# A Mamba scan with its front work in other slots and the engine of five inflow products chosen tile by tile

## The edit

- The inflow of states 8 and 14 is made by VectorE instead of GpSimd in tiles 6 and 7 of each chunk and in all tiles of chunk 7.
- The inflow of state 6 is made by VectorE instead of TensorE in tiles 0, 1 and 2 of chunks 0 to 6. Its row of B is broadcast by one more load a chunk.
- The inflow of state 4 is scaled by ScalarE and transposed, instead of multiplied by the diagonal matrix, in tiles 1 and 2 of chunks 0 to 6.
- Slots of the front work and of the out-projection are others.
- The buffer for the skip product is dropped; it goes through the one of y, later.

```diff
+ALSO_VECTOR = (8, 14)
 BY_POOL = (3, 5, 8, 11, 14, 15)
+LIGHT = (6, 7)
 BY_TENSOR = (0, 1, 4, 6, 9, 10, 13)
 BY_SCALAR = (10, 13)
-BROADCAST = tuple(sorted(BY_VECTOR + BY_POOL))
+SPARED, SPARING = (6,), (0, 1, 2)
+ALSO_SCALAR, SCALING = (4,), (1, 2)
+BROADCAST = tuple(sorted(BY_VECTOR + BY_POOL + SPARED))
+def vector_states(tile):
+    light = tile % JT in LIGHT or tile >= JT * (CHUNKS - 1)
+    if light:
+        return tuple(sorted(BY_VECTOR + ALSO_VECTOR))
+    return tuple(sorted(BY_VECTOR + SPARED)) if tile % JT in SPARING else BY_VECTOR
+def pool_states(tile):
+    return tuple(n for n in BROADCAST if n not in vector_states(tile) and n not in SPARED)
+def tensor_states(tile):
+    return tuple(n for n in BY_TENSOR if n not in vector_states(tile))
+def scaled_states(tile):
+    light = tile >= JT * (CHUNKS - 1)
+    return tuple(sorted(BY_SCALAR + ALSO_SCALAR)) if tile % JT in SCALING and not light else BY_SCALAR
+SCALED = [(tile, n) for tile in range(JT * CHUNKS) for n in scaled_states(tile)]
+def first_by_diag(n, c):
+    return next(j for j in range(JT) if n in tensor_states(JT * c + j) and n not in scaled_states(JT * c + j))
+def made(states_of, tile, n):
+    return sum(len(states_of(before)) for before in range(tile)) + sum(m <= n for m in states_of(tile))
...
-NORM, MEAN, CENTER = (4, 5, 7, 8), (6, 7, 8, 9), 11
-SQUARE, VARIANCE = (12, 14), (13, 14, 15, 17)
-RSTD, NEWTON, SCALE, AFFINE = 20, 23, 24, 26
+NORM, MEAN, CENTER = (6, 7, 8, 9), (8, 9, 10, 11), 13
+SQUARE, VARIANCE = (14, 15), (15, 16, 17, 19)
+RSTD, NEWTON, SCALE, AFFINE = 21, 23, 24, 26
-IN_MM = ((37, 38, 39, 40), (49, 50, 51, 52), (57, 58, 59, 60), (65, 66, 67, 68), (70, 71, 72, 73), (75, 76, 77, 78),
+IN_MM = ((31, 32, 33, 34), (44, 45, 46, 47), (55, 56, 57, 58), (59, 60, 61, 62), (68, 69, 70, 71), (74, 75, 76, 77),
          (81, 82, 83, 84), (87, 88, 89, 90))
-TAP3, CONV, TANH, SILU = 4, 7, 7, 9
+TAP3, CONV, TANH, SILU = 3, 5, 6, 8
-OUT_MM = ((None, None, None, None, None, None, None, 13), (17, 17, 18, 18, 20, 20, 21, 23),
-          (29, 30, 31, 31, 32, 34, 35, 37), (43, 44, 45, 46, 48, 49, 51, 52))
-OUT_ADD = (17, 27, 41, 56)
+OUT_MM = ((None, None, None, None, None, None, None, 12), (16, 18, 18, 20, 21, 22, 23, 24),
+          (27, 28, 29, 30, 35, 36, 37, 38), (41, 42, 43, 48, 49, 50, 51, 51))
+OUT_ADD = (15, 26, 40, 53)
-Y_COPY, SKIP_COPY, Y_BACK, Y_GATE, SKIP_SUM = 6, 7, Y_AFTER - 1, 9, 13
+Y_COPY, SKIP_COPY, Y_BACK, Y_GATE, SKIP_SUM = 6, 10, Y_AFTER - 1, 9, 14
...
-                            if scan and n + 1 in BY_VECTOR:
+                            if scan and n + 1 in vector_states(tile):
...
-                                if scan if m > n or j < JT - 1 else front:
+                                if (scan if m > n or j < JT - 1 else front) and m in pool_states(to):
...
-                            if (scan if target < STEPS else front) and nn in BY_TENSOR:
+                            if (scan if target < STEPS else front) and nn in tensor_states(inflow_for):
...
-                                wait(act, n_summed, STATE * tile)
-                                act.activation(skipped[:, :], xs[:, c % 2, j, :], ACT.Copy,
+                                wait(act, y_back, tile)
+                                act.activation(y_turned[:, :], xs[:, c % 2, j, :], ACT.Copy,
```

More of the change, by code:

```diff
@@ L34 @@
 BY_DIAG = tuple(n for n in BY_TENSOR if n not in BY_SCALAR)
-BROADCAST = tuple(sorted(BY_VECTOR + BY_POOL))
-N_V, N_T, N_S, N_G, N_P = len(BY_VECTOR), len(BY_TENSOR), len(BY_SCALAR), len(BY_DIAG), len(BY_POOL)
+SPARED, SPARING = (6,), (0, 1, 2)
+ALSO_SCALAR, SCALING = (4,), (1, 2)
+BROADCAST = tuple(sorted(BY_VECTOR + BY_POOL + SPARED))
+N_G = len(BY_DIAG)
+def vector_states(tile):
[15 more added lines that the diff above has]
+    return sum(len(states_of(before)) for before in range(tile)) + sum(m <= n for m in states_of(tile))
 N_B = len(BROADCAST)
@@ L221, in mamba_and_linear_attention @@
             y_turned = sb("y_turned", [P, T], layer0)
-            skipped = sb("skipped", [P, T], layer0)
             delta = sb("delta", [P, 2, T], layer0)
@@ L521, in sync_chunk @@
                                 v = BROADCAST.index(n)
-                                if n in BY_VECTOR:
-                                    wait(sp, dbu_ready, N_V * (JT * (c + 1) - 1) + BY_VECTOR.index(n) + 1)
+                                last = JT * (c + 1) - 1
+                                if last < 0:
+                                    pass
+                                elif n in vector_states(last) or n in SPARED:
+                                    wait(sp, dbu_ready, made(vector_states, last, n))
                                 else:
-                                    wait(sp, dbu_pool, N_P * (JT * (c + 1) - 1) + BY_POOL.index(n) + 1)
+                                    wait(sp, dbu_pool, made(pool_states, last, n))
                                 sp.dma_start(b_rows[:, v, :],
@@ L529, in sync_chunk @@
                                 w = BY_DIAG.index(n)
-                                wait(sp, dbu_mm, N_T * (JT * (c + 1) - 1) + BY_TENSOR.index(n) + 1)
+                                wait(sp, dbu_mm, made(tensor_states, JT * (c + 1) - 1, n) if c >= 0 else 0)
                                 sp.dma_start(b_diag[:, w, :, :], diag_d[w].rearrange("q (p c) -> p q c", p=P)
@@ L555, in scalar_chunk @@
                                 jn, nn = target // STATE % JT, target % STATE
+                                by_tensor = nn in tensor_states((step + 2) // STATE)
                                 if nn == 0:
                                     act.wait_ge(delta_ready, tile + 2)
-                                wait(act, h_ready, step + (0 if nn in BY_TENSOR else 3 - scans_before(nn)) if scan else 0)
-                                if nn == Y_AFTER + 3 and nn not in BY_TENSOR:
+                                wait(act, h_ready, step + (0 if by_tensor else 3 - scans_before(nn)) if scan else 0)
+                                if nn == Y_AFTER + 3:
                                     wait(act, gated, tile)
-                                if nn == DU_AFTER + 3 and nn not in BY_TENSOR:
+                                if nn == DU_AFTER + 3:
                                     wait(act, du_t_ready, tile + 2 if (front if j == JT - 1 else scan) else 0)
-                                act.activation(da[:, nn % X_RING, :] if nn in BY_TENSOR else x_ps[ring_bank(nn)][:, :],
+                                act.activation(da[:, nn % X_RING, :] if by_tensor else x_ps[ring_bank(nn)][:, :],
                                                delta[:, jn % 2, :], ACT.Exp,
@@ L568, in scalar_chunk @@
                             target = slot + SCALE_LEAD
-                            if (scan if target < STEPS else front) and target % STATE in BY_SCALAR:
+                            scaled_for = (step + SCALE_LEAD) // STATE
+                            if (scan if target < STEPS else front) and target % STATE in scaled_states(scaled_for):
                                 nn, jn, cn = target % STATE, target // STATE % JT, c + target // STEPS
-                                number = N_S * (JT * cn + jn) + BY_SCALAR.index(nn)
+                                number = SCALED.index((scaled_for, nn))
                                 act.wait_ge(du_t_ready, JT * cn + jn + 1)
@@ L574, in scalar_chunk @@
                                 if number >= SCALED_RING:
-                                    before, row = divmod(number - SCALED_RING, N_S)
-                                    act.wait_ge(dbu_mm, N_T * before + BY_TENSOR.index(BY_SCALAR[row]) + 1)
+                                    act.wait_ge(dbu_mm, made(tensor_states, *SCALED[number - SCALED_RING]))
                                 for q in range(BLOCKS):
@@ L675, in scalar_chunk @@
                                     act.wait_ge(du_turned, nt + 1)
-                                    wait(act, dbu_mm, N_T * (nt - 1))
+                                    wait(act, dbu_mm, made(tensor_states, nt - 2, STATE) if nt >= 2 else 0)
                                     act.activation(du_t[:, jn % 2, :], x_ps[DU_BANK][:, :], ACT.Copy).then_inc(du_t_ready, 1)
@@ L679, in scalar_chunk @@
                                     act.wait_ge(du_ready, nt + 1)
-                                    wait(act, dbu_ready, N_V * nt)
+                                    wait(act, dbu_ready, made(vector_states, tile, STATE) if tile >= 0 else 0)
                                     act.activation(du_ps[:, :], du[:, nt % 2, :], ACT.Copy).then_inc(du_copied, 1)
@@ L801, in carries_done @@
                                 return STEPS // CARRIES * c + (slot + back) // CARRIES + 1
-                            if scan and n + 1 in BY_VECTOR:
+                            if scan and n + 1 in vector_states(tile):
                                 nn = n + 1
-                                v = BY_VECTOR.index(nn)
-                                if v == 0:
```

(32 more changed lines are left out.)

## The computation

```python
# layer 0, on group-normalized x, as 4096 tokens of 512 channels
xn = layernorm(xf) * ln_w + ln_b
xin, z = split(xn @ in_proj_w.T)                  # 1024 inner channels each
xs = silu(causal_conv4(xin) + conv_b)
dt, B, C = split(xs @ x_proj_w.T)                 # ranks 32, 16, 16
delta = softplus(dt @ dt_proj_w.T + dt_proj_b)
for t in tokens:                                  # 16 states per inner channel
    h = exp(delta[t] * A) * h + (delta[t] * xs[t]) * B[t]
    y[t] = (h * C[t]).sum(states)
out = ((y + xs * D_skip) * silu(z)) @ out_proj_w.T
x = x + out                                       # then layer 1
```

## The kernel as it stood

| what | us |
|---|---|
| median of 3 runs (2186.5 to 2208.87) | 2193.15 |
| the profiled execution: time, span of its slowest core | 2194.57, 2192.8 |
| busy in that span: TensorE, VectorE | 1972.4 (90%), 1835.3 (84%) |
| busy in that span: GpSimd, ScalarE | 1778.1 (81%), 1575.3 (72%) |

### One profiled run, no edit

How to read it: one execution, slowest core, us unless ns; L and a number is a source line. 1 busy time by engine, 2 the same in 40 slices (tenths; PEclk the granted TensorE clock), 3 DMA queues, 4 the chain that set the end, 5 groups by cost and what they waited for, 6 DMA issues and landing times. The chain is left out here.

```text
span 2192.8 us, 33019 instructions; the slowest of 8 cores (2165.6 to 2192.8 us)
## 1 busy us (share of the span) xinstructions
PE 1972.4 (90%) x10966; PEld 1419.3 (65%) x10966; DVE 1835.3 (84%) x1975; ACT 1575.3 (72%) x2961; POOL 1778.1 (81%) x1058
## 2 busy tenths in 40 slices
PE   1788998999899989999899989999999999879999
PEld 1356675666566656667666756666666666658787
DVE  4689997999889989999889988998999888932464
ACT  1588887788688878788778877888788777633462
POOL 1079898889888998889888989899889999944472
PEclk9889999999999999999999999999999999989999
DMA  9040025100610061005310331015100710050001
GB/s 281 25 107 1 1 54 141 34 16 9 166 54 15 2 172 41 30 1 112 102 30 1 82 112 47 3 28 167 34 16 6 228 34 15 10 207 1 1 1 39
DMA packets 88871, 132.99 MB, mean 61 GB/s; under 512 B 24092, under 2 KB 46236, under 8 KB 88316
## 3 DMA queue, kind: packets, MB, share of 16 engines
q1 hardware_dynamic: 85532, 124.58, 20.2%
q10 hardware_dynamic: 3168, 6.29, 1.0%
HBM read 118.46 MB, written 12.39 MB: 60 GB/s over the span
## 5 line engine op out<-in xcount | busy, mean ns | idle before, releaser
L872 POOL TENSOR_TENSOR hs<-hs,c_rows 128x1024 f32<-128x1024 f32 x512 | 1118.9, 2192 | 11.3 <-DVE hs L830 10.5
L830 DVE TENSOR_TENSOR_SCAN hs<-bank,carry,hs 128x512 f32<-128x512 f32 x576 | 712.4, 1265 | 50.1 <-POOL hs L863 33.6
L1084 PEld LDWEIGHTS bank<-identity,hs 128*128 128x128 f32 x4096 | 482.3, 142 | 243.0 <-issue 202.5
L863 POOL TENSOR_TENSOR hs<-du,b_rows 128x512 f32<-128x512 f32 x384 | 493.2, 1284 | 161.0 <-issue 77.4
L830 DVE TENSOR_TENSOR_SCAN hs<-da,carry,bank 128x512 f32<-128x512 f32 x448 | 565.4, 1272 | 58.7 <-ACT da L564 30.6
L1084 PE MATMUL bank<-identity,hs 128*128 128x128 f32 x4096 | 555.2, 274 | 19.9 <-POOL hs L872 19.7
L564 ACT ACTIVATE bank<-delta,neg_a 128x512 f32<-128x512 f32 x576 | 390.4, 683 | 190.9 <-DVE hs L830 134.1
L918 PE MATMUL bank<-b_diag,du_t 128*128 128x128 f32 x2560 | 346.9, 279 | 30.9 <-DVE hs L830 27.8
L564 ACT ACTIVATE da<-delta,neg_a 128x512 f32<-128x512 f32 x448 | 319.7, 714 | 58.0 <-DVE hs L830 56.0
L918 PEld LDWEIGHTS bank<-b_diag,du_t 128*128 128x128 f32 x2560 | 314.6, 194 | 43.1 <-DVE hs L830 30.4
L953 PE MATMUL bank<-xn,w_in_x 128*128 128x512 f32 x512 | 260.7, 601 | 26.0 <-DVE xs L745 17.4
(11 more groups left out here) (217 smaller groups left out, 2367.7 us busy)
## 6 DMA issues: line engine op xcount, KB each, us to landing
c_rows<-b_and_c_rows SPq DMA_DIRECT2D x64, 512.0 KB, 12.2
b_rows<-b_and_c_rows SPq DMA_DIRECT2D x72, 256.0 KB, 12.1
w_out<-in_out_proj SPq DMA_DIRECT2D x30, 512.0 KB, 4.1
b_diag<-b_diagonals SPq DMA_DIRECT2D x35, 256.0 KB, 7.2
x<-x SPq DMA_DIRECT2D x8, 1024.0 KB, 12.2
xres<-in_x SPq DMA_DIRECT2D x28, 256.0 KB, 7.5
x<-xres SPq DMA_DIRECT2D x28, 256.0 KB, 2.4
xn<-in_x ACTq DMA_DIRECT2D x6, 1024.0 KB, 19.6
```

Of the source, the lines that this page charges most:

```text
L830: dve.tensor_tensor_scan(state(step), decay, inflow, carry[:, STATE * j + n:STATE * j + n + 1], ALU.mult, ALU.add).then_inc(h_ready, 1)
L863: pool.tensor_tensor(state(at), du[:, to % 2, :], b_rows[:, row, :], ALU.mult).then_inc(dbu_pool, 1)
L872: pool.tensor_tensor(hs[:, two, 0:T], hs[:, two, 1:], c_rows[:, n - 1:n + 1, :], ALU.mult).then_inc(hc_ready, 2)
L1084: mm = pe.matmul(y_ps[:, q * P:(q + 1) * P], weighted(STATE * (JT * c + js) + ns)[:, q * P:(q + 1) * P], identity[:, :], start=ns == 0 and ...
```

## Timing with the edit

New time over old: 1.0606, so slower.

| | us |
|---|---|
| before, median in the same comparison | 2198.63 |
| after, median | 2334.44 |
| ratio, with its 95% interval | 1.0606 (1.0555 to 1.0658) |
| median span of cores 4 to 7 in the profiled executions, before and after | 2181.2, 2320.4 |

The kernel is 136 us slower; 2155 us was forecast. In some executions one die of the chip (cores 0 to 3 or 4 to 7) runs at a lower clock than the other: the medians are over all executions, the ratios leave those out (in the first two experiments two of four, so that only the other two times are given), and the comparisons by tile use the mean of cores 4 to 7 of the profiled executions, whose median clock there was above the other die's or at most 0.002 under it.

What follows compares the result with a forecast made beforehand. The scan was taken as bound tile by tile: GpSimd in tiles 6, 7 and chunk 7, TensorE and VectorE by turns in tiles 0 to 5. 2193 - 20 - 20 = 2153 us; predicted 2155 us, between 2120 and 2185.

Steps and rivals of the forecast that it cites:

- The front slots: Tiles 0 to 5: parting the convolutions evens out the load, 3 us a chunk expected, 7 x 3 = 20 us.
- the crowding of VectorE by the convolutions: Convolutions crowd behind slots 66 to 96, where VectorE is 30.1 of 30.7 us busy; the front slots part them.
- the loss between engines: Tiles 0 to 5: about 6 us a chunk lost to waits between engines.
- Light tiles: Tiles 6 and 7, all chunk 7: two products leave GpSimd, tile about 24.8 us; 22 x 0.9 = 20 us won.
- State 6 on VectorE: Within the evening out of tiles 0 to 5: adds 2.0 us a chunk to VectorE, takes 1.6 us off TensorE.
- The counter-case: VectorE, 4.7 us more work per chunk, bounds everywhere; waits cost 4 us a chunk, chunk 7 wins 10: about 2210 us.
- State 4's move: Tiles 1 and 2, through ScalarE: about nothing, as ScalarE has room in tile 2 and little in tile 1.

Runs made afterwards that it cites:

- the first two experiments: Changed kernel with all slots put back, engine choices kept: 2197.65 and 2203.76 us; kernel before with the changed slots alone: 2301.53 and 2328.59 us; before, 2210.43 us.

## Review

### Why the prediction was wrong

**The front slots were to even out the load and bring 3 us a chunk: the step that failed.** They are the main cause of the loss. With the choice of engines kept and every slot put back, the kernel took 2198 and 2204 us, beside 2210 us for the kernel before; with the new slots alone on the kernel before, it took 2302 and 2329 us. A chunk in the middle of the scan lost 19.9 us (228.8 to 248.7) instead of gaining 3. The forecast took the crowding of VectorE by the convolutions for the loss between engines, and priced the new slots as relief. But a slot table also sets how far a producer stands ahead of its consumer. The distance from the last in-projection matmul to VectorE's convolution taps went from 7 to 5 slots, with 2 instead of 3 between ScalarE's tap and VectorE's taps, and VectorE's waits there rose from 12.8 to 44.5 us. Putting back the four distances from the in-projection to ScalarE's tap, VectorE's taps, the tanh and the SiLU took those waits to 16.9 us and gave 42 us, and putting back the in-projection slots with them 73 us of the 136 (46.6 and 90.9 us of 139.2 by the median span of cores 4 to 7).

**A hazard was missed.** The tanh of convolution tile 0 writes the xs rows which the out-projection of the chunk two before it still reads. Before, it stood four slots behind that matmul; the change put it one slot ahead. ScalarE stopped there six times, 33.4 us in all, and moving this in-projection two to three slots, which sets the tanh behind the matmul, gave back 23 us. These are not to be added to the 42 us: putting the distances back takes the stops away too. The slots stood in the diff, and the wait in the code; the prediction didn't set them side by side.

**The out-projection and the normalization weren't priced at all.** Their slots moved by one to three places, and each cost about as much as the other: put back one after the other, they shorten the median span of cores 4 to 7 by 24.3 and 26.6 us. No run took these stalls apart, but the traces show one place. ScalarE copies y for a transpose by TensorE in slots 6 and 22 of a chunk. The old normalization left slot 6 free and had its reciprocal root in slot 20; the new one puts a piece into slot 6, ahead of the copy, and the root into slot 21, right before the next copy. With only the normalization's slots changed beside the engines, TensorE waits 2.5 and 1.4 us a chunk for these two copies, with the old slots 0.0 and 0.2 us (means of cores 4 to 7, chunks 1 to 6).

**Light tiles: the direction right, the size too large.** Two inflow products less on GpSimd were to win 0.9 us in each of 22 light tiles (6 and 7 of a chunk, and all of chunk 7), 20 us. With the old slots, tile 7 wins 1.6 us (25.74 to 24.14), as GpSimd drops to 23.4 us. Tile 6 wins only 0.16 us: VectorE is busy 24.7 of 25.6 us there, and GpSimd's 2.2 us of idle time wait for its scans. Before, VectorE was busy 24.91 of the 25.73 us of tile 6, and the 1.35 us it was to get don't fit in; the forecast of 24.8 us for all light tiles passed over that. Six intervals of chunk 7 win 2.2 us together, as two of them got longer, by 1.8 and 0.9 us. That is 7 x 1.76 + 2.2 = 14.5 us.

**State 6 on VectorE: it was to help even out tiles 0 to 2, and lost in tile 0.** The inflow of state 6 was priced as 2.0 us a chunk more on VectorE and 1.6 us less on TensorE. With the old slots and the new engines tile 0 got 1.9 us longer, tile 1 0.5 and tile 3 0.35, and tile 2 1.0 shorter: 1.8 us lost a chunk, which eats what the light tiles win. Where the granted clock was 1.00, tile 0 took 26.5 to 26.6 us before and mostly 27.6 us with the new engines (27 and 30 of 48 stretches on all cores), so of the 1.9 us only some 1.1 us are there at full clock. The choice of engines alone moves the median span by -2.6 us on cores 4 to 7 and -7.2 us on cores 0 to 3, near nothing. (State 4's move and the shared skip buffer are in this sum and weren't separated.)

**The counter-case named the right sign for the wrong reason.** The case put against the forecast, 2210 us, had VectorE become the bound everywhere by its added work. It didn't: it has 45 us more work, but 89 us more idle time.

**Part of the loss passed through TensorE's clock.** In the changed kernel tile 2 took 32.2 us where the granted clock was 1.00, 33.6 us at 0.95 and 34.9 us at 0.90 (16, 3 and 29 of 48 stretches), with the same work. At full clock it is 2.9 us over the 29.3 us before, so the tile lost time without the clock, and the clock adds to it. With the in-projection behind the hazard moved, all 48 stretches are at 1.00 and take 31.9 us: what tile 2 got back by that is mostly clock. For the whole kernel the share of the clock wasn't separated by a run.

### What to carry to other kernels

In a kernel of slots, price a move by distances, not only by load: for each moved operation list what it waits for and who waits for it, with the slots of both, and look for pairs whose order or gap has changed. A buffer written for one chunk and still read for another makes such a pair, though the two operations stand in different tables. Where the engines are 72 to 90% busy, slack counts for more than work: here one slot or two less on four distances cost 42 us, the hazard's stops among them, while 38 us more work on VectorE cost nothing with the old slots.

### What the runs showed of the hardware

Short waits of TensorE cost twice. In tile 2 of chunk 4 it was busy 1.32 and 1.51 us of two stretches of 3 us, and the granted clock went from 1.00 to 0.70 and then 0.50 (that is 1.2 instead of 2.4 GHz); a pair of 128x512 matmuls took 1.91 us instead of 1.02, and a scan loop that had been late was later still. Finer stretches show 1.00 up to 1,196.2 us, 0.50 up to 1,203.0 us and 1.00 again behind, so 0.70 and 0.66 are means over a change of level. The Trainium skill ("TensorE: Matmul & The Clock Gate", Part 1) says that the activity gate of this clock passes half or all of its pulses; the levels of 0.50 and 1.00 here agree.

The same tile, tile 2 of chunks 6 and 5, at two other mean clocks (34.83 us at 0.90 stands above, in chunk 4):

```profile
core 4: us, PE busy (x) PEld busy (x) DVE busy (x) ACT busy (x) POOL busy (x), PEclk, DMA share, GB/s
...
1682.21:1715.85 33.64, 29.79 (x149) 19.41 (x148) 27.05 (x28) 23.88 (x47) 25.85 (x15) 0.95 0.08 25
1434.40:1466.56 32.16, 28.31 (x149) 18.56 (x148) 27.05 (x28) 23.88 (x47) 25.84 (x16) 1.00 0.08 25
```

VectorE, ScalarE and GpSimd are busy equally long in both, to 0.01 us; TensorE alone is busy longer, and the tile with it.

The two changes may not add up: the engine choices cost nothing with the old slots (2178.6 against 2181.2 us for the median of cores 4 to 7), but with the new ones the kernel with both has 2320.4 us there and the one with the slots alone 2283.6 us. The times of the whole kernel, 2334 us with both and 2302 and 2329 us with the slots alone, leave open how much of this holds.
